# Second head of GAT layer 2: logit rows through DRAM instead of TensorE's row products

## The edit

Rows 2 and 3 (head 1 of layer 2) are no longer products of TensorE. The twenty columns (2 x 10) are turned in one transpose into bank 5, copied by ScalarE to `rowst2`, stored by SyncE to DRAM and loaded from there onto all partitions, ahead of the experts' loads. One late product and one late copy swap places with row 1's. Units 7 and 9 take the place of 6 and 8 in `RELU`. VectorE makes a slopes pass ahead of the first weights, keeps two ahead for units 1 to 9 and one ahead after that; ahead of unit 10's slopes it waits for the load.

```diff
--- before.py
+++ after.py
@@ -208,6 +208,8 @@
         HSPLIT = 8
         scaled = (v3(reg(12288, HSPLIT * CW), HSPLIT), v3(reg(20224, (NT - HSPLIT) * CW), NT - HSPLIT))
         assert 5 * UNIT <= 12288 and 12288 + HSPLIT * CW <= 6 * UNIT and 20224 >= 6 * UNIT + NT * NP // 2 and 20224 + (NT - HSPLIT) * CW <= O_G
+        rowst2 = reg(12 * UNIT - P, P)
+        assert 20224 + 4 * D + 2 * N + NP <= 12 * UNIT - P
         junk2 = reg(20224 + 2 * D + 2 * N, NP).bitcast(BF16).rearrange("p (a b) -> p a b", a=2)
         LATER = (3, 7)
         LXT = reg(20224, len(LATER) * D).bitcast(F16).rearrange("p (b r k n) -> p b r k n", b=2, r=2, k=KC)
@@ -574,7 +576,7 @@
         WV_HIGH = 6
         assert XS + 4 == NT and max(m for ms in FIRST_AT.values() for m in ms) == 2 * KC - 1
         FCONST = 14
-        ROWS = (1, 0, 2, 3)
+        ROWS = (1, 0)
         GROUPS = ((0, HALFT), (HALFT, NT - 2), (NT - 2, NT))
         GATE_BANK = (4, 5, 4)
         RANK_BANK = (6, 7, 5)
@@ -594,7 +596,8 @@
         LAST_UNITS = (H1 * NT - 1, (H1 + H2) * NT - 1)
         PAIRS = NT // 2
 
-        RELU = (0, 2, 4, 6, 8)
+        RELU = (0, 2, 4, 7, 9)
+        ROWE1 = 16 * ((H1 + 1) // 2)
         SLOPED = [i for i in range(H2 * NT) if i not in RELU]
         U0 = H1 * NT
         ZADDS = 16
@@ -827,6 +830,10 @@
             sp.dma_start(LXT.rearrange("p b r k n -> p (b r k n)"), xl_d.bitcast(F16)).then_inc(late_rows, 16)
             sp.wait_ge(s_head_out, 5 * H1)
             sp.wait_ge(s_late_psum, 2 * len(LATER))
+            sp.wait_ge(s_cols_ready, 3)
+            sp.dma_start(rr_d[0:2 * NP].rearrange("(r p) -> r p", p=P), rowst2[0:2 * NT, :]).then_inc(s_cols_out, 16)
+            sp.wait_ge(s_cols_out, 48)
+            sp.dma_start(RR[:, 1, :, :].rearrange("p r n -> p (r n)"), rr_d[0:2 * NP].partition_broadcast(P)).then_inc(rr_in[1], 16)
             for u in graphed:
                 experts(u)
             sp.wait_ge(s_max_done, (H1 + H2) * NT)
@@ -1256,14 +1263,14 @@
                 relu(3)
                 relu(4)
                 row_out(0)
+                late_out(2)
                 row_out(1)
-                late_out(2)
                 late_out(3)
+                act.wait_ge(s_cols_psum, 4)
+                a.activation(rowst2[0:2 * NT, :], ps[5][0:2 * NT, 0:P], ACT.Copy).then_inc(s_cols_ready, 1)
                 for i in range(H2 * NT):
                     h, t = divmod(i, NT)
                     expo(H1 * NT + i, h, t)
-                    if i in (1, 3):
-                        row_out(2 + i // 2)
                     if h and t + 1 in SCALED:
                         head_scaled(H1, SCALED[t + 1])
                     if h and t in (4, 5):
@@ -1813,9 +1820,9 @@
                 dve.wait_ge(s_row_ready, 3)
                 for i in range(H2 * NT):
                     h, t = divmod(i, NT)
-                    while i and ahead < len(SLOPED) and SLOPED[ahead] <= i + 2:
+                    while ahead < len(SLOPED) and SLOPED[ahead] <= i + (2 if 0 < i < NT else 1):
                         if SLOPED[ahead] == NT:
-                            dve.wait_ge(s_row_ready, 5)
+                            dve.wait_ge(rr_in[1], ROWE1 + 16)
                         slopes(U0 + SLOPED[ahead], *divmod(SLOPED[ahead], NT))
                         ahead += 1
                     weights(U0 + i, i, t, 2)
@@ -2349,7 +2356,7 @@
                         elif C == CW and h >= 2:
                             pe.wait_ge(s_head_out, 5 * (h - 2) + b + 3)
                         elif C != CW:
-                            pe.wait_ge(s_row_ready, 5)
+                            pe.wait_ge(s_cols_ready, 3)
                     m = T.matmul(ps[sum_bank(h, b)][:, r * (C + 1):(r + 1) * (C + 1)], (PT1 if deep == 3 else PT)[i % deep][:, d * P:(d + 1) * P], feats,
                                  start=t == 0 and r == 0, stop=t == NT - 1, skip_group_check=True)
                     if unit in LAST_UNITS and r == 1:
@@ -2440,16 +2447,16 @@
             late_graph(0)
             late_graph(1)
             row(0)
+            late_graph(2)
             row(1)
-            late_graph(2)
             late_graph(3)
-            row(2)
+            pe.wait_ge(s_rcol_ready, 3)
+            pe.wait_ge(s_row_ready, 3)
+            T.transpose(ps[5][0:2 * NT, 0:P], RC[:, 1, :, :].rearrange("p r t -> p (r t)"), ident[:, :]).then_inc(s_cols_psum, 1)
             pe.wait_ge(s_late_ready, 2 * len(LATER))
             for i in range(H2 * NT):
                 h, t = divmod(i, NT)
                 aggregate(H1 * NT + i, i, t, h, C2, 2, h2x[:, t, h, :])
-                if i == 0:
-                    row(3)
                 if h and t in (4, 5, 6):
                     out_turned(t - 4)
             for n in range(NOUT):
```

## What the kernel has to compute

```python
def gat_conv(x, src, dst, W, a_src, a_dst, bias, H, C, n):
    h = (x @ W).reshape(n, H, C)
    s_src = (h * a_src).sum(-1)
    s_dst = (h * a_dst).sum(-1)
    e = jax.nn.leaky_relu(s_src[src] + s_dst[dst], NEG_SLOPE)
    emax = jax.ops.segment_max(e, dst, num_segments=n)
    ee = jnp.exp(e - emax[dst])
    denom = jax.ops.segment_sum(ee, dst, num_segments=n)
    alpha = ee / denom[dst]
    out = jax.ops.segment_sum(alpha[:, :, None] * h[src], dst, num_segments=n)
    return out.reshape(n, H * C) + bias
...
out1 = gat_conv(x_norm, src, dst, W1, a_src1, a_dst1, b1, H1, C1, N)
out2 = gat_conv(out1, src, dst, W2, a_src2, a_dst2, b2, H2, C2, N)
```

## Baseline

| | before |
|---|---|
| median of 3 runs | 971.42 us (971.34 to 977.25) |
| profiled execution | 971.28 us, span 969.5 us |
| TensorE busy | 918.2 us (95%) |
| VectorE busy | 748.0 us (77%) |
| ScalarE busy | 363.3 us (37%) |
| layer 2's units, 643.4 to 696.9 us | TensorE 47.59, VectorE 48.78, ScalarE 34.08 of 53.50 us, granted clock 1.00, DMA share 0.76 |

### Profiler output for the unedited kernel

One profiled execution on the slowest core, in us unless ns is written; L12 is line 12 of the kernel. 1 busy time (PEld: TensorE's weight loads), 2 busy tenths in 40 slices (PEclk: granted clock), 3 DMA queues, 4 the chain that ended last, 5 costly groups with the idle time before them and its releaser, 6 DMA issues.

```text
span 969.5 us, 17475 instructions
## 1 busy us (share of the span) xinstructions
PE 918.2 (95%) x6481; PEld 675.1 (70%) x6481; DVE 748.0 (77%) x1704; ACT 363.3 (37%) x484; POOL 132.7 (14%) x154
## 2 busy tenths in 40 slices
PE   6899999989999999999999999989998799999995
PEld 5667676756665565567799999669866666666662
DVE  7878999996976889796899997889989644444443
ACT  5751212123246325323345552355537222222220
POOL 3400000000002000000000000020010345555441
PEclk9999999999999999999999999999998899999998
DMA  9610221255366486477692000179285678778860
GB/s 323 193 57 32 69 71 61 82 183 211 115 217 225 169 272 215 148 259 268 229 373 95 29 1 1 33 162 368 101 310 204 262 188 191 193 173 202 198 158 4
DMA packets 65724, 161.01 MB, mean 166 GB/s; under 512 B 15188, under 2 KB 34518, under 8 KB 62698
## 3 DMA queue, kind: packets, MB, share of 16 engines
q1 hardware_dynamic: 50282, 113.90, 33.5%
q0 software_dynamic: 10944, 38.22, 16.4%
q10 hardware_dynamic: 4416, 7.78, 2.1%
HBM read 109.13 MB, written 50.51 MB: 165 GB/s over the span
## 4 chain that ended last, share of the span: by engine, by line
PE 77%; DVE 15%; issue 3%; ACT 2%; DMA 1%; DVEq 1%; POOLq 0%; ACTq 0%; SPq 0%; POOL 0%
PE PS L2054 50%; PE PS L2353 14%; PE PS L2155 3%; DVE arena L1622 2%; PE PS L2551 2%; PE PS L2236 1%; PE PS L2166 1%; PE PS L2372 1%; PE PS L2566 1%; DVE arena L1437 1%; DVE arena L1599 1%; DVE arena L1502 1%; PE PS L2223 1%; DVE arena L1944 1%; DVE arena L1501 1%
## 5 line engine op out<-in xcount | busy, mean ns | idle before, releaser
L2054 PE MATMUL PS<-arena 128*128 128x384 f16 (+7 forms) x3396 | 562.9, 321 | 7.5 <-DVE arena L2044 3.0
L2054 PEld LDWEIGHTS PS<-arena 128*128 128x128 f16 (+2 forms) x3396 | 319.3, 98 | 212.5 <-issue 10.6
L2353 PE MATMUL PS<-arena 128*128 128x193 f32 (+1 forms) x1200 | 178.5, 310 | 5.0 <-DVE arena L1622 4.4
L2353 PEld LDWEIGHTS PS<-arena 128*128 128x128 f32 x1200 | 176.3, 191 | 7.6 <-DVE arena L1622 5.1
L1194 ACT ACTIVATE arena<-arena,AS 128x1250 f32<-128x1250 f32 x60 | 80.0, 1339 | 73.5 <-DVE arena L1616 73.4
L1622 DVE SCALAR_TENSOR_TENSOR arena<-arena 128x1250 f32<-128x1250 f32 x60 | 87.2, 1454 | 9.4 <-PE PS L2353 5.5
L1502 DVE TENSOR_SCALAR arena<-arena 128x240 f16<-128x240 f16 x324 | 88.8, 274 | 0.0
L1616 DVE SCALAR_TENSOR_TENSOR arena<-arena,AS 128x1250 f32<-128x1250 f32 x55 | 83.0, 1511 | 0.3
L1501 DVE TENSOR_SCALAR arena<-arena 128x128 f16<-128x128 f16 x324 | 79.8, 246 | 0.1
L2043 DVE SCALAR_TENSOR_TENSOR arena<-PS,arena 128x768 f32<-128x768 f32 x27 | 25.8, 957 | 62.6 <-PE PS L2054 62.6
L1326 ACT ACTIVATE arena<-PS 128x1536 f16<-128x1536 f16 x27 | 39.1, 1449 | 74.4 <-PE PS L2551 74.4
(11 more groups left out here) (280 smaller groups left out, 943.3 us busy)
## 6 DMA issues: line engine op xcount, KB each, us to landing
arena<-in_L_ffn_W_dram SPq DMA_DIRECT2D x48, 384.0 KB, 4.0
fr_d<-arena SPq DMA_DIRECT2D x48, 384.0 KB, 3.0
arena<-fr_d SPq DMA_DIRECT2D x16, 1152.0 KB, 12.5
arena<-in_x_dram SPq DMA_DIRECT2D x18, 384.0 KB, 5.7
arena<-rr_d SPq DMA_DIRECT2D x4, 1280.0 KB, 8.6
g_d<-arena SPq DMA_DIRECT2D x10, 388.0 KB, 2.4
acc_d<-arena SPq DMA_DIRECT2D x10, 384.0 KB, 2.6
xf_d<-arena ACTq DMA_DIRECT2D x10, 384.0 KB, 3.4
```

Of the source, the lines that this page charges most:

```text
L2054: m = T.matmul(out, left[i][x], right[i][y], start=first and i + r == 0, stop=last and 3 * i + r == n - 1)
L2353: m = T.matmul(ps[sum_bank(h, b)][:, r * (C + 1):(r + 1) * (C + 1)], (PT1 if deep == 3 else PT)[i % deep][:, d * P:(d + 1) * P], feats, st ...
```

## Expected

The prediction took TensorE's row products to delay the second unit and VectorE to be the limit from about 669 us. It summed 971.4 - 4.3 = 967.1 us and predicted 967.2, 8 in 10 between 965.5 and 970.0.

## Measured

The kernel needs nearly the same time, 0.36% less.

Over 19 runs of each kernel the time went from a median of 972.97 us (970.45 to 977.25) to 969.31 us (966.87 to 971.19): ratio 0.9964, 95% interval 0.9953 to 0.9974, that is 3.5 us less (2.5 to 4.6). The profiled execution of after took 969.31 us with a span of 967.6 us; the share of TensorE stayed 95%, of VectorE 77%.

The account below looks back on a forecast made before the run.

Parts of the forecast that it names:

- Slope 1 in VectorE's wait and one late copy hidden: Start of layer 2: the first weights start at 644.4 us, 0.8 us earlier.
- Row 3's products and their wait: Between units 0 and 1: their removal brings the second unit's aggregation to 648.8 from 653.05, lead about 4.3 us through unit 8.
- the lower clock: Milder loss: TensorE idles 4.6 us before unit 0; a lower granted clock then would give back about 2 us.
- The shorter lead from unit 10 on: Lead over slopes one shorter; at the denominators VectorE waits about 1.1 us for unit 9, its gain already kept.
- The spread load: Rows' load from DRAM after a small store: lands at 655 to 659 us, while slope 10 wants it at 662.
- The way to slower: Spread load shares queues with accumulating transfers, lands near 668, delays unit 10 onward by 6 us: 973 us.
- The experts' loads: Loads behind the spread load: slide some 6 us, into slack.
- The closing chain: End of layer 2: moves about 4.4 us with the last weights, near 693.7 instead of 698.14.

Follow-up runs that it names:

- the order alone: Kernel before with new RELU units, slope lead and late tile/row 1 swap; rows 2 and 3 stay TensorE's products: 968.44 us, ratio 0.9952.
- the route alone: Kernel before with only rows 2 and 3 sent through DRAM (transpose, store, spread load), its order kept: 972.65 us against 973.17, ratio 0.9997.

## Review

### Why the prediction was right, and which of its steps were not

The kernel became 3.5 us faster (972.97 to 969.31 us as medians, ratio 0.9964, interval 0.9953 to 0.9974); the prediction had 4.3 us less and 967.2 us, with a range of 965.5 to 970.0. **The main cause of the gain is the new order at the head of layer 2, not the new route of the rows.** With the order alone the ratio was 0.9952 (0.9934 to 0.9969), with the route alone 0.9997 (0.9978 to 1.0017). In layer 2 the order alone shortened the stretch from the first to the last weights of the 20 units from 52.93 to 50.01 us, the route alone to 52.88. The prediction had most of its gain from the route. Its sum came out near by luck: a term that brought nothing, because the clock took it back, and terms that were left out or made too small nearly cancelled.

1. *Slope 1 in VectorE's wait and one late copy hidden, so that the first weights start 0.8 us earlier.* Right in kind. The granted clock falls for a while in the stretch ahead of layer 2's units, at a place that differs between executions, so only like traces are compared. Where it fell late, the first weights came 40.20 us after layer 1's last head before and 39.17 to 39.18 us with the new order, 1.0 us earlier. Where it fell earlier, so that TensorE's chain ended last, the swap of the late tile with row 1 brought more: 1.85 us (41.83 to 39.98) between the kernel with VectorE's order alone and that with the swap alone, whose clock fell at nearly the same place. TensorE used to wait 2.02 us between the products of rows 0 and 1 for ScalarE's copy; a late tile now fills that. The swap alone made the kernel 2.7 us faster (ratio 0.9972, 0.9955 to 0.9989). The prediction saw only ScalarE's side of it, the late copy, and made this term too small.

2. *Row 3's products and their wait, 2.47 and 1.48 us, leave the path between units 0 and 1, for a lead of some 4.3 us.* This step failed for the route. Of the 3.95 us, the wait goes by the order alone, since ScalarE copies row 2 in time: with the row products kept and only the order changed, they started right behind unit 0. The products themselves did leave, but with row 2's products (2.39 us, which stood ahead of unit 0) gone too, TensorE was idle for 3.43 us instead of 1.23 us before unit 0; units 0 and 1 then ran at a granted clock of 0.57 to 0.58 and gave back as much as the route had gained: the units' stretch, first to last weights, was 49.96 us with the whole change and 50.01 us with the order alone. With 26 unread products in that gap the clock stayed at 1.00 and the stretch fell from 49.96 to 48.36 us (the kernel took 965.78 us, ratio 0.9930, 0.9903 to 0.9957, in 6 runs); with the route alone it fell from 52.88 to 51.01 us by the same products, against 52.93 us before. So at the full clock the route is worth 1.6 to 1.9 us in this stretch and not some 4, because in the kernel before VectorE waited only 2.64 us in all ahead of the weights of units 1 to 9, and from there to the second last weights not at all. The prediction named the lower clock, behind 4.6 us of idle time and at about 2 us, as a loss that might come, and kept it out of the sum. Its size was right (1.6 and 1.9 us by the runs with the gap filled), and it belonged in the likeliest case. The Trainium skill, TensorE: Matmul & The Clock Gate, Part 1, says that the throttled state is the default and activity releases it. The traces agree: 0.57 to 0.58 behind 3.43 us of idle time, 1.00 where the gap was filled.

3. *The shorter lead from unit 10 on costs a wait of 1.1 us at the denominators.* The wait was there, 1.19 us. What the prediction missed is what it buys: with a lead of two each slopes pass writes over the buffer that the weights pass just ahead of it on VectorE reads, waits for its completion and starts 1.49 us behind its start. With a lead of one the distance is 1.37 us, so a unit takes 2.80 instead of 2.93 us. From unit 11's weights to the last it took 21.10 us with the whole change and 21.65 us with a lead of two in it; the time of the whole kernel didn't show this (967.37 us, ratio 0.9951, 0.9928 to 0.9973, against 0.9964). VectorE's order by itself (slope 1 first, units 7 and 9, the lead) took the units' stretch from 52.93 to 50.01 us and the whole by ratio 0.9963 (0.9947 to 0.9978). Of these 2.9 us, slope 1 ahead of the first weights made 1.7 in the stretch by itself. The rest falls to the lead and to units 7 and 9 in place of 6 and 8; neither was run alone on the kernel before, so their shares stay open.

4. *The spread load lands at 655 to 659 us, in time.* In time, but later: its small store took up to 6.0 us beside the accumulating transfers, its load 12.4 us, and it landed at 662.25 us, 1.8 us before its first reader. In the faster kernel with the gap filled it landed 11.6 us after its issue at 650.07, at 661.7, 0.4 us before its first reader. The way to slower, a load that lands near 668 us, was closer than the prediction had it. The experts' loads behind it began 7.1 us later (643.45 to 650.53 us), about as forecast.

5. *The closing chain moves with the last weights.* It did: 5.05 to 5.06 us from the last weights to the reciprocals in every trace. The last weights came 3.2 us earlier in the profiled executions (698.14 to 694.93), 4.4 forecast. But 1.4 us of this lies ahead of everything that was changed: layer 1's last head ended at 603.63 instead of 605.01 us. From there the closing reciprocals came 98.19 us later before and 96.36 after, 1.8 us less, although in the second of these traces the clock fell early.

What stays open in part: two kernels shortened the units' stretch by 1.7 and 1.9 us (slope 1 first alone, and the route with the gap filled) and yet took as long as before (ratios 1.0006 and 1.0007, each within about 0.0016). Their intervals hardly leave room for these gains. A lower clock goes with it: the mean granted clock was 0.9804 and 0.9808 in their 12 runs each against 0.9837 in 23 runs of the kernel before on the same chip, and there 0.001 less went with some 0.76 us more. That makes an estimated 2.5 and 2.2 us, about the gain. For the two kernels with a part of the order that did become faster, the mean clock was 0.9836 and 0.9842 against 0.9833. Where in the kernel the clock is lost, and whether the change causes it, is not shown: the part behind layer 2 was 267.9 and 267.1 us long against 266.3 before, but it ranged from 265.4 to 268.0 over all kernels, with one trace of each.

### What to carry to other kernels

Work taken off TensorE just ahead of a burst may leave it idle long enough that the clock falls, and the burst gives the time back: count the idle time that remains, not only the products removed, and try filling it. Time taken off TensorE is also worth hardly more than what the engine behind it really waits for, here 2.64 us. Where two engines take turns on one buffer, put independent work of the waiting engine between the turns: here such a swap filled a wait of 2.02 us and made the kernel 2.7 us faster (1.1 to 4.4). In a chain that one engine bounds, a pass that reuses the buffer of the pass just ahead of it pays for that completion in each turn, so a shorter lead can give the shorter period (2.80 against 2.93 us), though no whole time here showed it. When stages of two traces are compared, check first that the granted clock fell at the same places, and compare the mean clock over many runs before a vanished gain is called a puzzle.

### What the runs showed of the hardware

- The granted clock of TensorE was 1.00 or 0.50 in stretches without a change (2.4 or 1.2 GHz). It fell around unit 0, behind 3.2 to 3.5 us of idle time, in the three traces of kernels with the new route and an open gap: for some 3.4 us with the whole change, and for 6 us or more with the route alone and with the lead of two. In the last of these another 1.23 us of idle time lay ahead of the transpose, and the clock stayed at 0.50 for 6 us while TensorE was busy throughout. Behind 1.16 to 1.57 us of idle time at the same place it did not fall.
- From the issue of a 10 KB store to DRAM to the next issue, which waits for it, it took 6.0 us with the whole change and 5.5 to 6.7 us in the four other kernels with the new route, while other transfers, accumulating ones among them, kept all DMA engines busy (share 1.04 with the whole change). The Trainium skill, DMA: Bandwidth & Descriptors, Latency and other measured facts, has 0.2 us on average and 2 us at high load for an access to HBM. The measured time is of a whole store with its completion and not of one access, and it is well above both; no run here isolated the reason.
- Dependence of a VectorE pass on the completion of the pass just ahead of it showed as 0.12 us (1.49 against 1.37 us from the start of a 128x1250 weights pass to the start of the slopes pass behind it).
- The mean granted clock of a run differs from run to run of one kernel (0.979 to 0.987 in 23 runs of the kernel before), and the slower runs are those with the lower clock (some 0.76 us for 0.001).
